# Softplus moved from the last projection pass into the gaps of a recurrence

**Profile.** How to read it: one execution, slowest core, us unless ns; L and a number is a source line. 1 busy time by engine, 2 the same in 40 slices (tenths; PEclk the granted TensorE clock), 3 DMA queues, 4 the chain that set the end, 5 groups by cost and what they waited for, 6 DMA issues and landing times.

```text
span 1208.7 us, 15961 instructions
## 1 busy us (share of the span) xinstructions
PE 1165.7 (96%) x5984; PEld 970.3 (80%) x5984; DVE 695.8 (58%) x1078; ACT 523.5 (43%) x788; POOL 335.7 (28%) x180
## 2 busy tenths in 40 slices
PE   6899999997798999999999999999999999999997
PEld 5799999973577888888888888888888888888886
DVE  2366766669867555555555555555555555555553
ACT  2355665576533434444443343434443343444431
POOL 0000005020333333333444333333344333333340
PEclk9999999999999999999999999999999999999999
DMA  9988777711111222222222332222222332222202
GB/s 354 394 283 287 256 260 249 242 40 44 36 42 61 90 86 69 69 69 69 69 69 86 94 96 71 69 69 69 69 69 69 102 92 84 69 69 69 69 35 70
DMA packets 81422, 137.94 MB, mean 114 GB/s; under 512 B 3888, under 2 KB 39728, under 8 KB 81392
## 3 DMA queue, kind: packets, MB, share of 16 engines
q1 hardware_dynamic: 81392, 137.51, 34.8%
HBM read 103.95 MB, written 33.55 MB: 114 GB/s over the span
## 4 chain that ended last, share of the span: by engine, by line
PE 88%; DVE 7%; DMA 3%; ACT 1%; issue 0%; POOL 0%; SPq 0%; POOLq 0%; DVEq 0%
PE bank L747 10%; PE bank L755 9%; PE bank L756 9%; PE bank L759 9%; PE bank L741 9%; PE bank L740 9%; PE bank L668 9%; PE bank L795 5%; PE bank L681 4%; DMA ring<-x_rev 3%; PE bank L716 3%; PE bank L722 2%; PE bank L730 2%; PE bank L731 2%; DVE bc L545 2%; PE bank L695 2%
## 5 line engine op out<-in xcount | busy, mean ns | idle before, releaser
L355 POOL TENSOR_TENSOR x_lo<-x_f,x_hi 128x512 fp32r<-128x512 f32 x128 | 164.2, 1315 | 606.5 <-ACT x_hi L435 606.5
L464 ACT ACTIVATE h_f<-z_f 128x512 f32<-128x512 f32 x128 | 80.9, 632 | 351.7 <-DVE z_f L622 351.6
L626 DVE TENSOR_TENSOR hT_lo<-bank,hT_hi 128x512 fp32r<-128x512 f32 x128 | 88.5, 691 | 216.8 <-ACT hT_hi L468 216.7
L755 PE MATMUL bank<-wh_hi,hT_hi 128*128 128x512 f32 x512 | 200.7, 392 | 0.0
L756 PE MATMUL bank<-wh_lo,hT_hi 128*128 128x512 f32 x512 | 199.9, 390 | 0.0
L741 PE MATMUL bank<-wx_lo,x_hi 128*128 128x512 f32 x512 | 199.8, 390 | 0.0
L740 PE MATMUL bank<-wx_hi,x_hi 128*128 128x512 f32 x512 | 199.6, 390 | 0.0
L622 DVE TENSOR_TENSOR z_f<-bank,b_rows 128x512 f32<-128x512 f32 x128 | 88.5, 692 | 121.2 <-PE bank L759 120.9
L668 PE MATMUL bank<-ring 128*128 128x128 f32 x1024 | 138.7, 280 | 15.3 <-DMA ring<-x_rev 15.3
L349 POOL TENSOR_TENSOR x_lo<-x_f,x_hi 128x2048 fp32r<-128x2048 f32 x32 | 147.9, 4621 | 7.0 <-DVE soft_end L538 5.6
L747 PE MATMUL bank<-wx_hi,x_lo 128*128 128x512 f32 x512 | 145.1, 405 | 0.4 <-POOL x_lo L355 0.4
(11 more groups left out here) (83 smaller groups left out, 1578.2 us busy)
## 6 DMA issues: line engine op xcount, KB each, us to landing
ring<-hankel SPq DMA_DIRECT2D x64, 512.0 KB, 4.3
ring<-x_rev SPq DMA_DIRECT2D x64, 512.0 KB, 5.3
x_f<-x_dtb SPq DMA_DIRECT2D x32, 1024.0 KB, 8.2
out<-x_f SPq DMA_DIRECT2D x31, 1024.0 KB, 5.3
wx_f<-Wx SPq DMA_DIRECT2D x1, 1024.0 KB, 8.0
wh_f<-Wh SPq DMA_DIRECT2D x1, 1024.0 KB, 8.0
out<-x_f SPq DMA_DIRECT2D x4, 256.0 KB, 2.2
wp_f<-Wp SPq DMA_DIRECT2D x1, 384.0 KB, 9.8
```

Of the source, the lines that this page charges most:

```text
L355: nc.gpsimd.tensor_tensor(x1_lo[:, c], x1_f[par][:, c], f(x1_hi[:, c]), ALU.subtract)\
L464: nc.scalar.activation(h_f[:], z_f[:], ACT.Tanh).then_inc(h_ready, 1)
L626: nc.vector.tensor_tensor(hT_lo[:], turned_h, f(hT_hi[:]), ALU.subtract).then_inc(htlo_ready, 1)
L755: nc.tensor.matmul(z, hT_hi[:, k], wh_hi[:, k], start=False, stop=False)
```

**Starting point.**

| what | before |
|---|---|
| time, median of 3 runs | 1212.12 us (1210.01 to 1213.63) |
| the profiled execution | 1210.98 us, its span 1208.7 us |
| busy of the span: PE, DVE, ACT, POOL | 96%, 58%, 43%, 28% |
| 276 to 290 us (last pass): PE, DVE, ACT busy | 10.84, 13.37, 8.74 of 14 us |
| 290 to 304 us (last pass): PE, DVE, ACT busy | 9.44, 12.80, 7.71 of 14 us |
| 318 to 332 us: PE busy, granted clock | 10.79 of 14 us, 0.80 |
| 500 to 600 us (recurrence): PE, DVE, ACT busy | 100.00, 54.32, 40.30 of 100 us |
| PE waiting, 256 to 330 us | 14.2 us |
| PE waiting, 330 to 392 us | 5.9 us, all for tanh |
| PE waiting, 392 us to the end | 1.8 us |

**Reference program.**

```python
# layer 0: x is (128 batch, 128 time, 512), N = 64
conv = conv_b + sum(x_pad[:, k:k + L, :] * conv_w[k, 0] for k in range(K))   # K = 128
proj = conv @ Wp + bp
B_t = softplus(proj[..., :N])
C_t = tanh(proj[..., N:])
u = x @ Ws + bs
state = decay * state + dt * B_t * u_t          # over time
x1 = x + (C_t * state) @ Wo + bo
# layer 1
h = tanh(h @ Wh + x1_t @ Wx + b)                # 128 steps, one after the other
out = x1 + h
```

**Modification.** Only the softplus of the first two pairs of tiles (EARLY = 2) stays in the last pass. For the others, pair q is done during groups 2(q-2) and 2(q-2)+1 of the recurrence: both abs after the addition of b in the first step of the even group, exp in that step too, ln in the fourth step of the even group between two table loads (to ln's set and back to tanh's), and the two sums in the first two steps of the odd group. In the last pass the turned and projected tiles have three PSUM banks each in place of two and one more slot in SBUF, the first group's layer 0 work is put at earlier tiles, and GpSimd no longer waits for the abs of the last pair before it makes the second x_lo.

```diff
-SOFT_SLOTS = 3
+SOFT_SLOTS = 2
+EARLY = 2
-SLOTS = 3
+SLOTS = 4
-        LAST_TURN, LAST_PROJ = bank[0:2], bank[2:4]
+        LAST_TURN, LAST_PROJ = bank[0:2] + bank[7:8], bank[2:5]
         def groups(engine, body):
-            body(0, 0, True, False)
-            body(1, 1, True, False)
-            with engine.Fori(1, GROUPS // 2 - 1) as pair:
-                body(2 * pair, 0, False, False)
-                body(2 * pair + 1, 1, False, False)
-            body(GROUPS - 2, 0, False, False)
-            body(GROUPS - 1, 1, False, True)
+            body(0, 0, True, False, EARLY)
+            body(1, 1, True, False, EARLY)
+            with engine.Fori(1, PAIRS - EARLY) as pair:
+                body(2 * pair, 0, False, False, pair + EARLY)
+                body(2 * pair + 1, 1, False, False, pair + EARLY)
+            for g in range(GROUPS - 2 * EARLY, GROUPS):
+                body(g, g % 2, False, g == GROUPS - 1, None)
...
# GpSimd
-            pool.wait_ge(abs_ready, BANKS - 1)
             x_rest(1, 1)
...
# ScalarE, last pass
                     nc.scalar.preload_act_table_set("natural_log_exp_and_others")
-                if m >= 5 and m % 2:
+                if m in (5, 7):
                     soft_exp((m - 5) // 2)
-                if m >= 6 and m % 2 == 0:
+                if m in (6, 8):
                     soft_ln((m - 6) // 2)
+                if m == 8:
+                    nc.scalar.preload_act_table_set("exp_and_others")
...
-            soft_ln(PAIRS - 3)
-            for q in range(PAIRS - 2, PAIRS):
-                soft_exp(q)
-                soft_ln(q)
...
# ScalarE, steps
+                    if q is not None and par == 0 and s == 3:
+                        nc.scalar.preload_act_table_set("natural_log_exp_and_others")
+                        soft_ln(q)
+                        nc.scalar.preload_act_table_set("exp_and_others")
                     if s == 0:
                         u_copy(g + 1)
                         tanh_c(g + 1, 1 - par)
+                        if q is not None and par == 0:
+                            soft_exp(q)
...
# VectorE, last pass
-                soft_abs(m)
+                if m < 2 * EARLY:
+                    dve.wait_ge(proj_added, BANKS * LAST + m + 1)
+                    soft_abs(m // 2, m % 2)
                 if m in summed:
-                    soft_sum(summed[m])
+                    soft_sum(*summed[m])
...
# VectorE, steps, between the addition of b (z_f) and hT_lo
+                    if q is not None and s == 0 and par == 0:
+                        soft_abs(q, 0)
+                        soft_abs(q, 1)
+                    if q is not None and s < 2 and par == 1:
+                        soft_sum(q, s)
...
-                    if first and t:
-                        for m in kept[t - 1]:
-                            soft_sum(m)
...
# TensorE, turn and project
-                    pe.wait_ge(turn_copied, BANKS * c + m - 1)
+                    pe.wait_ge(turn_copied, BANKS * c + m - 2)
+                    if m == 2:
+                        pe.wait_ge(proj_added, BANKS * c)
...
-                wait(pe, proj_added, BANKS * c + n - 1)
+                wait(pe, proj_added, BANKS * c + n - (2 if c == LAST else 1))
```

More of the change, by code:

```diff
@@ L75, in build @@
             turned_hl = sb(split, "turned_hl", [P, 2, 2, 512], F32R)
-        turned = sb(ctx, "turned", [P, SLOTS + 1, 512])
+        turned = sb(ctx, "turned", [P, SLOTS, 512])
         vec = sb(ctx, "vec", [P, VECTORS])
@@ L99, in build @@
         wo_hi = sb(ctx, "wo_hi", [P, D], F32R)
-        soft_kept = sb(ctx, "soft_kept", [P, SOFT_SLOTS, 512])
+        soft_slots = sb(ctx, "soft_slots", [P, SOFT_SLOTS, 512])
         with ExitStack() as first:
@@ L124, in build @@
         with ExitStack() as gap:
-            soft_end = sb(gap, "soft_end", [P, 6, 512])
+            sb(gap, "gap", [P, 6, 512])
             x1_lo = sb(gap, "x1_lo", [P, KC, G, BATCH], F32R)
@@ L133, in soft @@
         def soft(q):
-            if q < 4 or 7 <= q < 13:
-                return x1_f1[:, q if q < 4 else (q - 7) % 4].rearrange("p t b -> p (t b)")
-            return soft_kept[:, q - 4] if q < 7 else soft_end[:, q - 12]
+            return soft_slots[:, q if isinstance(q, int) and q < EARLY else 0]
         def rows_of_b(par):
@@ L171, in turn_bank @@
         def turn_bank(c, m):
-            return LAST_TURN[m % 2] if c == LAST else TURN[m % 2]
+            return LAST_TURN[m % 3] if c == LAST else TURN[m % 2]
         def proj_bank(c, m):
-            return LAST_PROJ[m % 2] if c == LAST else PROJ[m % 2]
+            return LAST_PROJ[m % 3] if c == LAST else PROJ[m % 2]
         def turned_slot(c, m):
@@ L286, in _, with stores_and_loads @@
             sp.dma_start(b_rows[:], b.partition_broadcast(P)).then_inc(b_loaded, DMA)
-            def stores_and_loads(g, par, first, last):
+            def stores_and_loads(g, par, first, last, q):
                 if not (last or (isinstance(g, int) and g == GROUPS - 2)):
@@ L444, in _, with steps @@
                     nc.scalar.preload_act_table_set("natural_log_exp_and_others")
-                if m >= 5 and m % 2:
+                if m in (5, 7):
                     soft_exp((m - 5) // 2)
-                if m >= 6 and m % 2 == 0:
+                if m in (6, 8):
                     soft_ln((m - 6) // 2)
-                if m == 10:
+                if m == 8:
+                    nc.scalar.preload_act_table_set("exp_and_others")
+                if m == 9:
                     u_copy(0)
-                if m == 18:
+                if m == 15:
                     y_copy(0)
-                if m in (23, 24, 27, 28):
-                    x1_copy(0, 0, ((23, 24, 27, 28).index(m),))
-            soft_ln(PAIRS - 3)
-            for q in range(PAIRS - 2, PAIRS):
-                soft_exp(q)
-                soft_ln(q)
-            def steps(g, par, first, last):
+                if m in (20, 21, 24, 25):
+                    x1_copy(0, 0, ((20, 21, 24, 25).index(m),))
+            def steps(g, par, first, last, q):
                 for s in range(G):
@@ L532, in _, with soft_abs, soft_sum @@
                       .then_inc(wo_scaled, 1)
[L534 to L538, removed]
+            def soft_abs(q, par):
+                rows = rows_of_b(par)
+                nc.vector.tensor_scalar(soft(q)[rows, :].bitcast(U32), bc[rows, bass.ds((2 * q + par) * 512, 512)].bitcast(U32),
                                         0x7fffffff, None, ALU.bitwise_and).then_inc(abs_ready, 1)
[L541 to L545, removed]
+            def soft_sum(q, par):
+                dve.wait_ge(ln_ready, q + 1)
+                rows = rows_of_b(par)
+                v = bc[rows, bass.ds((2 * q + par) * 512, 512)]
+                nc.vector.scalar_tensor_tensor(out=v, in0=v, scalar=0.0, in1=soft(q)[rows, :], op0=ALU.max, op1=ALU.add)\
                   .then_inc(b_ready, 1)
@@ L592, in x1_sum, with steps @@
                                                    op0=ALU.add, op1=ALU.add).then_inc(x1_ready, 1)
-            summed = {6: 0, 7: 1, 8: 2, 9: 3, 13: 4, 14: 5, 16: 6, 18: 7, 20: 14, 21: 15, 22: 16, 23: 17,
-                      26: 18, 27: 19, 28: 20, 29: 21, 30: 22, 31: 23}
-            kept = ((24, 25), (8, 9), (10, 11), (12, 13), (26, 27), (28, 29), (30, 31))
+            summed = {6: (0, 0), 7: (0, 1), 8: (1, 0), 10: (1, 1)}
             for m in range(BANKS):
                 add_proj(LAST, m)
-                soft_abs(m)
+                if m < 2 * EARLY:
+                    dve.wait_ge(proj_added, BANKS * LAST + m + 1)
+                    soft_abs(m // 2, m % 2)
                 if m in summed:
-                    soft_sum(summed[m])
-                if m == 10:
+                    soft_sum(*summed[m])
+                if m == 9:
                     dve.wait_ge(b_ready, 1)
                     u_to_v(0, 0)
[L605 to L608, removed]
+                if m in (10, 11):
+                    state(0, 2 * (m - 10))
+                    state(0, 2 * (m - 10) + 1)
+                if m == 12:
                     state_to_y(0)
-                if m == 17:
+                if m == 14:
                     y_rest(0)
-                if m in (20, 21, 24, 25):
-                    x1_sum(0, 0, ((20, 21, 24, 25).index(m),))
+                if m in (17, 18, 21, 22):
+                    x1_sum(0, 0, ((17, 18, 21, 22).index(m),))
             dve.wait_ge(b_loaded, DMA)
-            def steps(g, par, first, last):
+            def steps(g, par, first, last, q):
                 for s in range(G):
@@ L770, in _ @@
                     project(LAST, m - LAG)
-                if m == 20:
+                if m == 17:
                     wo_product(0, FIRST_XB, range(0, 2))
-                if m == 24:
+                if m == 21:
                     pe.wait_ge(x1_ready, 2)
```

**Estimate beforehand.** VectorE was taken to bind the last pass and PE the recurrence; 14 + 1.3 + 8, about 23 us, come back, less 0 to 2 us for added work, giving 1188.5 us, between 1182 and 1196.

**After the run.** New time over old: 0.9779, so faster.

The kernel after takes 1185.14 us (median of 4 runs, 1184.82 to 1186.63) against 1211.74 us before (4 runs, 1210.01 to 1213.63). The ratio is 0.9779, with a 95% interval of 0.9765 to 0.9793. The profiled execution of after took 1186.63 us, its span 1184.5 us, so the spans differ by 24.2 us where the medians differ by 26.6.

What follows compares the result with a forecast made beforehand.

Steps and rivals of the forecast that it cites:

- The last pass: In the last pass, tiles at TensorE's 1.30 us each bring the first z at about 311 us, giving back 14 us.
- The table load in front of the first tanh: On ScalarE before the first tanh, the load of 1.28 us goes, counted as 1.3 us in the sum.
- The first two groups: First two groups of the recurrence: of 12.6 us excess, 3 to 4 us stay and some 8 us come back.
- The work added to the steps: Per pair of groups, 3.2 us on ScalarE, two abs and two sums on VectorE; 0 to 2 us for all.
- The way to lose: Abs held 4 us by GpSimd's x_lo, some 2.5 us lost in 14 pairs, about 1224 us; chance slower 0.03.

**Why the prediction was right, and where its terms were off.**

The prediction gave 1188.5 us, between 1182 and 1196 us; 1185.14 us was measured.

**The main cause.** In the last pass of the kernel before, VectorE had for each of 32 tiles an addition of 0.69 us and an abs, for 18 of them also the sum, and it was busy 46.7 of the 49 us from 276 to 325 us while TensorE was busy 37.6. With only VectorE's 28 late abs and 28 late sums taken out of the kernel before, it took 1184.83 us, the time of the kernel after (1185.14). With only ScalarE's 14 late exp and 14 ln taken out it took 1212.73 us, no change from 1212.51; TensorE's clock fell to 0.77 there, so that this run alone would not clear ScalarE, but with VectorE's part gone and all exp and ln kept the time was already that of the kernel after. The gain of 26.6 us is VectorE's time, freed where it bound and spent again where it waits.

**The last pass, forecast to give back 14 us by bringing the first z (the first step's sum, to which VectorE adds b) from 324.9 to 311 us.** It came at 311.00 us in place of 324.90, 13.9 us earlier. The reckoning by TensorE's own pace of 1.30 us per tile held.

**The table load in front of the first tanh, counted as 1.3 us of its own.** The size was right: the first tanh started 2.01 us after the addition of b before and 0.73 us after, 1.28 us less. But the forecast put it down to the load being gone, and that was not needed. With VectorE's late softplus alone left out, the load of 1.28 us was still there and ended 1.17 us before the tanh could start. It was on the path only because the last abs came late: that abs took 4.12 us beside GpSimd's x_lo, ScalarE's last exp and ln stood behind it, and the load behind them. In the trace of before:

```profile
319.00 4.99 POOL L349 TENSOR_TENSOR x_lo<-x_f,x_hi 128x2048 fp32r<-128x2048 f32 x1 [5.58 <-DVE soft_end L538]
324.31 0.63 ACT L416 ACTIVATE soft_end<-soft_end 128x512 f32<-128x512 f32 x1 [5.84 <-DVE soft_end L538]
```

The abs started at 320.15 us, x_lo ran to 323.99, and the abs ended at 324.27. The Trainium skill, page "SBUF — State Buffer", section "SBUF: two separate sides", says that GpSimd shares a pair of ports with those VectorE instructions that use two ports for one tensor or have two inputs in SBUF (these only against a GpSimd instruction that reads SBUF), and that whichever starts first keeps the pair for its whole instruction while the other is blocked. This trace agrees: the abs, 0.42 us elsewhere, ended 0.28 us after x_lo did. Over the whole kernel abs and sums took 49.8 us of VectorE before and 35.2 us after for the same 32 and 32, so 14.6 us of them had been delay. Before the first z it was 7.8 us: there 32 abs and 18 sums took 33.6 us, and by the durations of 0.42 and 0.68 us that they have elsewhere they would take an estimated 25.8. Five of them hold nearly all of it, two abs (4.12 and 1.40 us) and three sums (1.76 us each), and each lies beside an instruction of GpSimd. So a good part of VectorE's full load in the last pass was itself waiting for GpSimd, which the trace counts as busy; what the gain would have been without it was not measured.

**The first two groups, forecast to give back some 8 us besides the load.** Load and groups together were 9.3 us in the forecast and 11.4 us in the traces (67.0 to 55.6 us). The term was too small because 3 to 4 us over the length of later groups were expected to stay, and only 55.6 - 2 x 27.3 = 1.0 us did. The 14 sums put off into these groups were the larger part: with them alone left out of the kernel before, it took 1204.85 us against 1211.17, and the two groups took 59.5 us. The rest, 3.9 us, is TensorE's wait at the first tanh and the granted clock of 0.80 and 0.95 behind it, which became 1.00; these two were not run apart.

**The work added to the steps, forecast at 0 to 2 us.** With all softplus in the steps left out of the kernel after, it took 1184.82 us against 1185.14: the added work costs nothing that the times can show, and 0.5 us in all by the traces. Two table loads and a ln, 3.2 us, lie in a gap of 4.7 us, and 1.48 us of it are left. That gap, and not the cheapness of a load, is the reason: with two more loads in the same place the kernel took 1198.58 us, 13.4 us more. By the slack it should be 2.56 - 1.48 = 1.1 us for each of 14 pairs, 15 us; 0.96 us each was measured. The Trainium skill, page "ScalarE: Activation LUTs", section "What ACT_TABLE_LOAD costs", gives about 1283 ns for the load and about 1380 ns more for draining the engine, about 2.66 us for every switch. The 1.28 us agrees with this trace. The drain is not seen in it: load, ln and load follow each other with 10 to 20 ns between them, and the measured 0.96 us per pair leaves no room for it. By the page's price two switches and a ln would be an estimated 6.0 us, more than the gap, and the change would have cost time; here the measurement decides.

**The way to lose, an abs held for 4 us by GpSimd in each pair.** It did not happen. GpSimd's x_lo ran to 585.79 us in the group read here, and the two abs started at 586.14, 0.35 us later, and took 0.87 us together. The margin was as small as the trace before had shown (0.4 us), and no pair lost it: none of the kernel's 32 abs took more than 0.43 us.

**The bank and slot added to the last pass**, for which the forecast counted nothing, gave nothing: with two banks and three slots, as before, the kernel took 1185.37 us.

**The sum.** About 23 us were forecast, 14 + 1.3 + 8; from 1212.1 us that leads to 1189 us, or up to 1191 with the 0 to 2 us of added work, so the stated 1188.5 lies just below its own sum. The gain was larger than forecast: the spans differ by 24.2 us, the medians by 26.6. The parts are 13.9 + 11.4 - 1.1 = 24.2 us, the difference of the spans. Nearly all of the other 2.4 us is the choice of the profiled executions: that of before was 0.8 us under its median, that of after 1.5 us over its own.

**What to carry to other kernels.**

Work that is cheap by its own duration is dear on the engine that binds a stage and free in a gap of a stage that another engine binds; so read the busy times by stage and look first at what the binding engine could do later. Price a gap by the idle time before the instruction that has to be on time (here 4.71 us before a tanh), subtract what is put in, and expect next to no cost up to there and nearly one for one beyond. Compare an instruction's duration with its duration elsewhere: time for which another engine holds it stands in the trace as busy. An engine that finishes a stage late takes with it what stands behind it in order, here an exp, a ln and a table load, and here none of these had to be removed for itself.

**What the runs showed of the hardware that was not expected.**

- A switch of ScalarE's table set took 1.28 us and nothing besides, also four times close together: the five instructions from 334.39 us, four loads and a ln, had the tanh behind them at 340.20, which is 4 x 1.28 + 0.63 us and 0.06 us more.
- Where exp and ln were left out of the kernel before, the granted clock fell earlier and further (0.77, 0.86 and 0.88 in the stretches of 14 us from 290, 304 and 318 us) than in the kernel before, which had 1.00, 1.00 and 0.80 there. TensorE had been about as busy in the 14 us ahead of them, 10.40 us against 10.84, and waited for VectorE in both. What tips it was not tried.
